# The fold of a batch's halves: from a shared PSUM tile in PE's slot 7 to the batch's own accumulator in slot 6

## What was changed

The fold writes into columns 0 to 511 of its own batch's psR (which `ret` has just been copied from) in place of psA, and stands in slot 6 of PE's order in place of slot 7. Its waits on psA's other users go; turn_x loses its waits on the fold's readers; the weighing that reuses a psR two batches later waits for those readers in place of the copy. The two readers take one row of 512 in place of two of 256.

```diff
@@ turn_x(b)
-                if b >= 3:
-                    pe.wait_ge(neg_ready, b - 2)
-                    pe.wait_ge(pos_ready, b - 2)
@@ weigh(k)
                 if j == 0 and b >= 2:
-                    pe.wait_ge(ret_out, b - 1)
+                    pe.wait_ge(neg_ready, b - 1)
+                    pe.wait_ge(pos_ready, b - 1)
@@ fold_halves(b)
                 pe.wait_ge(ret_out, b + 1)
-                pe.wait_ge(seq_out, min(b + 3, nb))
-                if b >= 1:
-                    pe.wait_ge(neg_ready, b)
-                    pe.wait_ge(pos_ready, b)
                 for t in range(tiles):
-                    last = pe.matmul(psA[:, t // 4, t % 4 * C:(t % 4 + 1) * C], ret[:, t * P:(t + 1) * P], fold,
+                    last = pe.matmul(psR[b % 2][:, t * C:(t + 1) * C], ret[:, t * P:(t + 1) * P], fold,
                                      start=True, stop=True)
@@ PE's order
-                if j == 7 and 0 <= b - 1 < nb:
+                if j == 6 and 0 <= b - 1 < nb:
                     fold_halves(b - 1)
@@ positive_part(b), VectorE
-                dve.scalar_tensor_tensor(out=y.rearrange("p (h c) -> p h c", h=2), in0=psA[:, :, 0:4 * C], scalar=0.0,
-                                         in1=X[:, b * tiles * C:(b + 1) * tiles * C].rearrange("p (h c) -> p h c", h=2),
+                dve.scalar_tensor_tensor(out=y, in0=psR[b % 2][:, 0:tiles * C], scalar=0.0,
+                                         in1=X[:, b * tiles * C:(b + 1) * tiles * C],
@@ negative_part(b), ScalarE
-                act.activation(neg.rearrange("p (h c) -> p h c", h=2), psA[:, :, 0:4 * C], ACT.Relu,
+                act.activation(neg, psR[b % 2][:, 0:tiles * C], ACT.Relu,
```

## What the kernel has to compute

```python
seq_fts = jnp.einsum('bnc,cf->bnf', x, W1) + b1
f1 = seq_fts @ a1 + ba1[0]
f2 = seq_fts @ a2 + ba2[0]
logits = f1[:, None, :] + f2[:, :, None]
logits = jax.nn.leaky_relu(logits, negative_slope=0.01)
attention = jnp.where(adj > 0, logits, jnp.float32(NEG_BIG))
coefs = jax.nn.softmax(attention, axis=1)
ret = jnp.einsum('bij,bjf->bif', coefs, seq_fts)
return jax.nn.elu(ret)
...
x = _layernorm(x + _L2_gnn_ref(x, adj, ...), axis=-1)
```

## Where the time went without the edit

| | before |
|---|---|
| median of 3 runs | 6071.91 us (6066.46 to 6073.42) |
| the profiled execution's own time | 6070.47 us |
| its span | 6068.7 us |
| PE busy in the span | 97% |
| DVE busy | 86% |
| ACT busy | 87% |
| in 4162 to 4187 us (third layer): PE, DVE, ACT busy | 17.80, 17.35, 18.73 of 25.00 us |
| fold, L1131: 128 matmuls, busy | 17.2 us |
| negative part on ACT, L1279: 8, busy | 4.8 us |

### Its profile

One profiled execution on the slowest core, in us unless ns is written; L12 is line 12 of the kernel. 1 busy time (PEld: TensorE's weight loads), 2 busy tenths in 40 slices (PEclk: granted clock), 3 DMA queues, 4 the chain that ended last, 5 costly groups with the idle time before them and its releaser, 6 DMA issues. The chain is left out here.

```text
span 6068.7 us, 131996 instructions
## 1 busy us (share of the span) xinstructions
PE 5891.6 (97%) x53828; PEld 2700.6 (45%) x53828; DVE 5202.7 (86%) x8890; ACT 5285.7 (87%) x6081; POOL 650.7 (11%) x441
## 2 busy tenths in 40 slices
PE   8999999999999999999999999987799999999999
PEld 2333333333333333333333333334576767767666
DVE  7999999999999999999999999966577777777777
ACT  7999999999999998989989899967588888888887
POOL 0000000000000000000000000013212112112121
PEclk9999999999999999999999999988799999999999
DMA  1000000000000000000000000015100000000000
GB/s 40 19 19 19 19 19 19 19 19 19 19 19 17 17 19 19 19 15 19 19 15 19 19 19 19 15 46 154 46 23 24 20 24 24 20 24 24 20 24 10
DMA packets 108872, 147.66 MB, mean 24 GB/s; under 512 B 15926, under 2 KB 83510, under 8 KB 108278
## 3 DMA queue, kind: packets, MB, share of 16 engines
q1 hardware_dynamic: 108278, 139.22, 7.3%
HBM read 137.10 MB, written 2.10 MB: 23 GB/s over the span
## 5 line engine op out<-in xcount | busy, mean ns | idle before, releaser
L253 ACT ACTIVATE a_hidden<-a_B,a_A 128x1024 f32<-128x1024 f32 x3200 | 3435.4, 1139 | 286.2 <-PE apsS L207 282.5
L329 DVE TENSOR_SCALAR a_hidden<-a_B,a_A 128x1024 f32<-128x1024 f32 x4992 | 3481.5, 766 | 198.0 <-PE apsS L207 172.7
L207 PE MATMUL apsS<-a_hidden,a_w_sel 128*32 128x512 f32 x32768 | 3561.4, 593 | 2.8 <-DVE a_hidden L329 2.8
L207 PEld LDWEIGHTS apsS<-a_hidden,a_w_sel 128*32 128x32 f32 x32768 | 1045.4, 110 | 2405.7 <-issue 2022.2
L699 ACT ACTIVATE Z<-m3S,bias 128x1024 f32<-128x1024 f32 x512 | 570.1, 1114 | 311.1 <-PE m3S L642 311.1
L749 DVE CUSTOM_DVE_ANT_0 Z<-Z,mask 128x1024 f32<-128x1024 f32 x512 | 624.9, 1221 | 122.5 <-ACT Z L699 120.2
L762 DVE COPY PT<-m3T 128x512 f32<-128x512 f32 x512 | 354.2, 692 | 322.2 <-PE m3T L654 321.6
L654 PE MATMUL m3T<-ident,Z 128*128 128x128 f32 x4096 | 565.3, 278 | 43.3 <-DVE PT L762 40.9
L707 ACT ACTIVATE Z<-Z,negm 128x1024 f32<-128x1024 f32 x512 | 589.1, 1151 | 12.0 <-DVE negm L755 12.0
L654 PEld LDWEIGHTS m3T<-ident,Z 128*128 128x128 f32 x4096 | 440.7, 141 | 285.2 <-issue 277.5
L119 POOL TENSOR_SCALAR a_mask<-a_adj_in 128x1024 f32<-128x1024 int32 x128 | 181.4, 1417 | 3439.4 <-DVE small L338 2951.0
(11 more groups left out here) (163 smaller groups left out, 2651.5 us busy)
## 6 DMA issues: line engine op xcount, KB each, us to landing
a_adj_in<-adj SPq DMA_DIRECT2D x128, 512.0 KB, 3.2
adj_in<-adj SPq DMA_DIRECT2D x128, 512.0 KB, 3.8
out<-yn SPq DMA_DIRECT2D x64, 32.0 KB, 1.5
wqT<-L_wqT SPq DMA_DIRECT2D x1, 130.0 KB, 2.8
wkT<-L_wkT SPq DMA_DIRECT2D x1, 130.0 KB, 2.9
wvT<-L_wvT SPq DMA_DIRECT2D x1, 130.0 KB, 2.8
wp<-L_gnn_Wp SPq DMA_DIRECT2D x1, 128.0 KB, 3.0
a_w_sel<-L_gnn_W SPq DMA_DIRECT2D x2, 0.2 KB, 6.7
```

Of the source, the lines that this page charges most:

```text
L207: last = pe.matmul(psS[k % 2][32 * q:32 * q + 32, h * HALF:(h + 1) * HALF], w["sel"][layer][:, 30 - 2 * p:62 - 2 * p], hidden[:, (k * GROU ...
L253: act.activation(hidden[:, (k * GROUPS + p) % SLOTS, q, :], B2[:, g % 2, :], ACT.Relu, bias=A2[:, g % 2, pair:pair + 1]).then_inc(hid_act, 1)
L329: dve.tensor_scalar(hidden[:, (k * GROUPS + p) % SLOTS, q, :], B2[:, g % 2, :], A2[:, g % 2, pair:pair + 1], 0.0, ALU.add, ALU.max).then_i ...
```

## Measured

The edit hardly moved the run time (-0.24%).

The kernel after takes 6055.31 us (median of 14 runs, 6054.40 to 6066.25) against 6069.77 us (14 runs, 6065.99 to 6080.30): ratio 0.9976, 95% interval 0.9968 to 0.9983, which is 10 to 19 us. A second series on the chip, the same kernel after in 11 runs, gave 6061.60 against 6070.71 us, 0.9984 (0.9975 to 0.9993). So the gain is clear, and its size is known to some 5 us only. The fastest runs of the first series are 11.6 us apart (6054.40 and 6065.99). Ratios are estimated from all runs of both kernels, so they can lie up to 0.0006 from the quotient of the medians.

The account below looks back on a forecast made before the run. The prediction took the third layer as bound by a round of waits between ScalarE and VectorE, with the fold on the path. 6071.9 us less 8.2 (four waits) and 2.4 (the other two) gave 6061 us, between 6054 and 6068.

Parts of the forecast that it names:

- No engine is full in this layer, and a stop of ScalarE stops VectorE too: Third layer: the step is a round of waits between ScalarE and VectorE; whatever stops ScalarE in its order stops both.
- The negative part waits because PE reaches the fold only after a turn and the weighing: At a batch's last step ScalarE's negative part waits for the fold: six waits of 13.0 us over the third layer.
- The fold fits into PE's gap of 3.71 us with its 2.00 us, at no price: PE idles 3.71 us before the next turn; the 2.00 us fold fits there, and the negative part starts 1.54 us earlier.
- The waits that change hands cost nothing: Waits that turn_x loses were long satisfied, and the later weighing comes after the two reads anyway; both priced at zero.
- The four waits that the trace shows give back 8.2 us: In the stretch read of the third layer, the negative part's four waits for the fold, 8.2 us together, all go.
- Of the other two, the seventh batch's and the last one's, half of 4.8 us is won: Remaining two of six waits, 4.8 us: the last batch has nothing to hide its fold, so about 2.4 us is won.
- The sum, 10.6 us: Whole kernel: 8.2 us from four waits and 2.4 us from the other two, taken from 6071.9 us, gives 6061 us.
- The chances: 0.40 for faster by over 0.2%, 0.54 for within 0.2%: Whole kernel's time against before: faster by over 0.2% 0.40, within 0.2% 0.54, slower by over 0.2% 0.06.
- The wait priced by itself: Third layer: the gain counted only the negative part's waits for the fold, taking waits of VectorE's maximum and masks as unchanged.
- Slower, if PE parks in slot 6 for a late copy: Late copies of the halves hold PE, the next turn and VectorE up to 2.00 us in seven batches: 6086 us; slower 0.06.

## Review

### Why the prediction was right in its direction, and where it missed

The main cause: the fold, 2.0 us of PE work per batch, moved from a place where ScalarE, and VectorE behind it, stood waiting for it, into a stretch in which PE was idle. What ScalarE waited for, in batches 2 to 6, was a fold that stood behind a turn and a weighing, and PE ran these two at the lower clock after an idle gap (in the third batch 5.89 us from the turn's start to the fold's end, in the first, at full clock, 4.42). The move of the slot alone, with the old PSUM tile and the old waits, gave 0.9983 (0.9974 to 0.9992) of the time before; the new PSUM place alone gave 1.0002 (0.9993 to 1.0011). In the middle of the layer, from the first to the seventh negative part, the profile has 168.27 us before, 158.13 with the full change, 158.02 with the slot alone and 168.51 with the place alone.

- *No engine is full in this layer, and a stop of ScalarE stops VectorE too.* Held. ScalarE's waits for the fold fell from 13.0 to 2.1 us, VectorE's behind them from 28.4 to 15.8 us, and the layer, from its first copy of xT to its last write, from 235.95 to 224.78 us. The Trainium skill, "Perfetto Trace Analysis", section "Optimization Strategy", says to find the semaphore behind a gap and what instruction sets it, and to make that start sooner; the trace agrees with 10.9 us less waiting and an 11.2 us shorter layer.
- *The negative part waits because PE reaches the fold only after a turn and the weighing.* Held in part, and the prediction did not see the rest. In the first batch the same order made no wait, with 4.42 us from the turn's start to the fold's end. In batches 2 to 6 PE came back from 3.57 to 3.71 us of idle time at the low clock, that chain took 1.47 to 2.62 us longer, and the waits of 1.54 to 2.69 us are this to within 0.07 us. So the order cost what it did because this chain ran slowly. The change takes the fold out of the chain, and with it the wait, at either clock: in the fifth batch after, turn and weighing still took 1.01 and 3.68 us, and nothing waited. Filling the gap with other work and leaving the fold behind the weighing was not tried, so what a held clock alone would give is not shown.
- *The fold fits into PE's gap of 3.71 us with its 2.00 us, at no price.* Held: it takes 1.95 us there and leaves 1.92 us idle. With the fold done twice, 3.74 us, the copy-to-negative-part time of a middle batch stayed at 10.00 us (10.01 with the fold once).
- *The waits that change hands cost nothing.* Held: with the new place alone the time did not move.
- *The four waits that the trace shows give back 8.2 us.* Held, 8.7 us by the fifth batch's negative part.
- *Of the other two, the seventh batch's and the last one's, half of 4.8 us is won.* The attribution failed. The fifth wait was the sixth batch's, 2.69 us, just beyond the stretch that was read; the seventh batch had no wait at all, and the last one's stayed, 2.16 before and 2.09 us after. Halving the sum gave 2.4 us in place of 2.69, so the miss cost 0.3 us; that the two are so close is luck.
- *The sum, 10.6 us.* The layer gave 11.17 us in the profile, with one wait of 1.43 us handed back on the way and 1.38 us won in the drain, neither of which the prediction had. That these two cancel is luck: the first stands behind a weighing of 2.92 us in place of 1.94, the second comes from a weighing of 1.94 us in place of 3.32. The measured medians give 14.5 us in one series and 9.1 us in the other. No run ties what lies outside the layer to the change: that time, in code that is the same, differed by 9 us between the eight profiled runs, and 4.7 us of it stood between the two profiles first compared.
- *The chances: 0.40 for faster by over 0.2%, 0.54 for within 0.2%.* The two series of the same kernel fall on either side, at 0.9976 and 0.9984, so they do not say which of the two it is.
- *The wait priced by itself.* This step was too thin, though the sum came out. It priced only the wait for the fold. When the fold was put in slot 7 ahead of the weighing, that wait went just as well, to 2.1 us, and yet the time stayed at 0.9996 (0.9987 to 1.0005): PE's turns came late, VectorE waited 13.6 us for them, and the gain was gone. There PE came back from the gap at half clock, and the fold took 3.62 us. What paid was that the work went where PE had nothing to do; the prediction named the gap but did not price what happens without it. How much of this loss is the order and how much the low clock stays open: with the gap filled besides, the fold in that place took 1.95 us in one batch, and that batch lost nothing.
- *Slower, if PE parks in slot 6 for a late copy.* Did not happen: PE's fold waited for the copy once, 1.1 us, and that in the last batch, as before the change.

### What to carry to other kernels

When two engines hand work back and forth and a third feeds them, read the third one's order for work that they wait for, and look for an idle stretch of it between the time that its input is ready and the time that its result is read: in the middle of this layer work moved there was free, even twice as much (3.74 us in a gap of 3.7), while in the last batch, where nothing hides it, the doubled fold took 7.09 us. It is not enough that the wait goes: put ahead of the weighing, behind the gap, the fold passed its delay on to the next reader (13.6 us of waits for turns). Compare the times of the same instructions with and without idle time ahead of them, too: a chain that follows a gap can be slow by its clock, as here 5.89 us in place of 4.42. And where a gain is a few microseconds in six thousand, compare the stretch that the change touches in the traces, as unchanged parts vary by as much.

### What the runs showed of the hardware that was not expected

The granted clock of TensorE falls in two ways here. With the fold in slot 7 ahead of the weighing, it stood at 0.50, the lower of its two levels (1.2 of 2.4 GHz), after 3.70 us of idle PE in the third layer, and the same fold took 3.62 us in place of 1.95. The Trainium skill, "TensorE: Matmul & The Clock Gate", section "Part 1: The HAM clock gate (the "warmup" mystery)", says that the throttled state is the default and activity releases it; the trace of this layer agrees: in the kernel before it was 0.50 after 3.71 us of idle time and 1.00 in the stretch of the fold that follows. After 1.92 us of idle time it was 1.00 in one batch of the full change, after 1.79 us it was 0.50 in another, and after 1.91 us it was 0.50 with the fold done in slot 6 and again in slot 7, so a filled gap does not hold it for sure. Two stretches right after the idle time (columns: stretch, us, busy time of PE, PEld, DVE, ACT and POOL with instructions, granted clock, DMA share, GB/s), first with the full change:

```profile
4166.30:4166.90 0.60, 0.59 (x10) 0.49 (x10) 0.56 (x3) 0.60 (x1) 0.00 (x0) 1.00 0.86 257
```

and then with the gap filled and the fold in slot 7:

```profile
4173.60:4174.40 0.80, 0.80 (x9) 0.80 (x9) 0.76 (x3) 0.80 (x1) 0.00 (x0) 0.50 0.76 227
```

In the fourth layer it also fell with PE busy the whole time. One such stretch, before:

```profile
5705.00:5707.00 2.00, 2.00 (x24) 1.83 (x20) 1.09 (x4) 2.00 (x4) 0.00 (x0) 1.00 0.04 8
...
5709.00:5711.00 2.00, 2.00 (x8) 0.69 (x4) 0.30 (x2) 0.00 (x0) 2.00 (x1) 0.50 0.02 4
...
5713.00:5715.00 2.00, 2.00 (x34) 1.83 (x34) 1.91 (x5) 2.00 (x4) 0.00 (x0) 1.00 0.00 0
```

PE is busy for 2.00 of 2.00 us in each row, by a profile that models the ends of matmuls, and yet runs at the lower level in the middle one. No idle time of PE shows in this stretch, so here the measurement and the rule cited above part; what brings the drop about, these runs do not show.
